# An adaLN attention block with a ternary-weight FFN: q, k, v as three fp32r products, a shorter reciprocal, bf16 transposes and a new fixed order

### What is the reference?

```python
# x: (8, 256, 512); attention block first, then the quantized FFN, added to x
scale, shift = split(cond[:, None] @ W_emb + b_emb)
xn = rms_norm(x, g_norm) * (1 + scale) + shift
q, k, v = heads(xn @ W_qkv)                      # 16 heads of 32
q, k = rms_norm(q, g_q), rms_norm(k, g_k)
attn = softmax(q @ k.T * 32 ** -0.5)
o = attn @ v
y = o + o @ W_out
# bitlinear(x, w): x rounded to 8 bits per row, w to {-1, 0, 1} by mean(|w|)
h = silu(bitlinear(y, w1)) * bitlinear(y, w3)    # hidden 1408
out = x + bitlinear(h, w2)
```

### Which lines change?

W_qkv and x_mod are each split in two fp32r parts, hi (a rounded copy) and lo (the rest), and q, k, v become hi·hi + lo·hi + hi·lo: 72 matmuls in place of 24. The reciprocal of the sums, equal along 32 partitions, is taken on one column per 32-wide block between two block transposes. y and h are rounded by writing int16, cast to bf16, and transposed in bf16. x is loaded ahead of the pack, the FFN pieces in the order 0 to 11 with the first w2 piece waiting for all splits of W_qkv; steps and banks are ordered anew.

```diff
 "sp":
-        load_pack 0 / load_x 0 / load_emb 0 / load_qkv 0 / load_emb 1 / load_qkv 1 / load_emb 2 / load_qkv 2
-        load_emb 3 / load_qkv 3 / load_ffn 8 / load_qkv 4 / load_qkv 5 / load_ffn 2 / load_out 0 / load_ffn 10
-        load_ffn 9 / load_ffn 7 / load_ffn 5 / load_ffn 1 / load_ffn 11 / load_ffn 3 / load_ffn 4 / load_ffn 0
-        load_ffn 6 / store 0 / store 1
+        load_x 0 / load_pack 0 / load_emb 0 / load_qkv 0 / load_emb 1 / load_qkv 1 / load_emb 2 / load_qkv 2
+        load_emb 3 / load_qkv 3 / load_qkv 4 / load_qkv 5 / load_ffn 0 / load_ffn 1 / load_ffn 2 / load_ffn 3
+        load_out 0 / load_ffn 4 / load_ffn 5 / load_ffn 6 / load_ffn 7 / load_ffn 8 / load_ffn 9 / load_ffn 10
+        load_ffn 11 / store 0 / store 1
 "pool":
-        eye 1 / eye 3 / round 1 / round 0 / round 4 / round 7 / round 6 / round 11
+        x_lo 0 / x_lo 1 / w_lo 5 / eye 0 / eye 3 / eye 1 / round 0 / round 2 / round 5 / round 6 / round 7
+        round 10 / round 9
 "pe":
-        turn_x 1 / turn_x 2 / turn_x 3 / turn_x 0 / qk 0 / qk 1 / qk 2 / qk_last 0 / qk_last 1 / v 0 / qk_last 2
-        v 1 / qk_last 3 / turn_qk 1 / turn_qk 0 / v 2 / scores 0 / v 3 / turn_qk 2 / scores 2 / turn_m 0
-        turn_qk 3 / scores_t 0 / scores 1 / turn_m 2 / scores 3 / total 2 / den 0 / turn_m 1 / pv 0 / scores_t 1
...
+        turn_x 1 / turn_x 3 / turn_x 0 / turn_x 2 / qk 0 / qk 2 / qk 1 / qk 3 / qk 5 / qk 4 / qk 6 / qk 7 / qk 8
+        qk_last 1 / qk_last 0 / qk_last 2 / qk_last 3 / v 0 / v 2 / v 1 / turn_qk 1 / turn_qk 0 / v 3 / scores 0
+        turn_qk 2 / total 0 / turn_qk 3 / scores 2 / turn_m 0 / scores_t 0 / scores 1 / turn_m 2 / den 0 / pv 0
+        turn_m 1 / scores 3 / scores_t 1 / proj 0 / total 1 / scores_t 2 / turn_m 3 / pv 1 / total 2 / den 1
...
 "dve": (its new start)
+        sel 0 / square_x 1 / vecs 0 / newton_x 0 / norm_x 1 / norm_x 0 / emb 0 / mod_x 0 / x_hi 0 / w_lo 0 / emb 1
+        w_hi 1 / w_lo 1 / emb 2 / mod_x 2 / x_hi 2 / x_lo 2 / emb 3 / w_lo 2 / w_lo 3 / x_lo 3 / w_hi 4 / w_hi 5
+        w_lo 4 / reduce 1 / reduce 0 / reduce 2 / newton 0 / norm 0 / norm 1 / reduce 3 / newton 1 / norm 2
...
+                    if k == first_w2:
+                        for u in range(6):
+                            sp.wait_ge(*made("w_hi", u))
+                            sp.wait_ge(*made("w_lo", u))
...
+                    act.copy(x_hi[:, k, :], x_mod[:, k, :]).then_inc(READY[name]["act"], 1)
...
+                    act.copy(w_qkv_hi[:, k, :], w_qkv_sb[:, k, :]).then_inc(READY[name]["act"], 1)
...
+                    dve.tensor_tensor(w_qkv_lo[:, k, :], w_qkv_sb[:, k, :], w_qkv_hi[:, k, :].bitcast(F32), ALU.subtract)\
+                       .then_inc(READY[name]["dve"], 1)
...
-                        ins = pe.matmul(bank[BANK[use]][:, :], x_mod[:, c, t * P:(t + 1) * P], qkv_w(2, c),
-                                        start=(c == 0), stop=(c == KC - 1))
+                    for product in range(3):
+                        pe.wait_ge(*made("w_lo" if product == 2 else "w_hi", 4 + pair))
+                        for c in (2 * pair, 2 * pair + 1):
+                            pe.wait_ge(*made("x_lo" if product == 1 else "x_hi", c))
+                            a = x_lo if product == 1 else x_hi
+                            w = w_qkv_lo if product == 2 else w_qkv_hi
+                            ins = pe.matmul(bank[BANK[use]][:, :], a[:, c, t * P:(t + 1) * P], qkv_w(w, 2, c),
...
-                    dve.reciprocal(den_inv[:, k % 2, :], bank[BANK["den", k]][:, 0:2 * P])\
+                    dve.transpose(den_inv[:, k % 2, :], bank[BANK["den", k]][:, 0:2 * P]).then_inc(den_turned, 1)
+                    dve.wait_ge(den_turned, n + 1)
+                    dve.reciprocal(den_few[:, k % 2, :], den_inv[:, k % 2, :].rearrange("p (b j) -> p b j", j=HD)[:, :, 0])\
+                       .then_inc(den_turned, 1)
+                    dve.wait_ge(den_turned, n + 2)
+                    dve.transpose(den_inv[:, k % 2, :], den_few[:, k % 2, :].unsqueeze(2).to_broadcast([P, HALF, HD]))\
                        .then_inc(empty[BANK["den", k]], 1)
...
-                    dve.tensor_scalar(h_f[:, t, lo:lo + width], h_f[:, t, lo:lo + width], h_kap[:, t:t + 1], MAGIC,
-                                      ALU.mult, ALU.add).then_inc(READY[name]["dve"], 1)
+                    if t:
+                        dve.wait_ge(*made("cast_h", c))
+                    dve.tensor_scalar(h_i[:, lo:lo + width], h_f[:, t, lo:lo + width], h_kap[:, t:t + 1], None, ALU.mult)\
+                       .then_inc(READY[name]["dve"], 1)
+                elif name == "cast_h":
...
+                    dve.tensor_copy(h_b[:, lo:lo + width], h_i[:, lo:lo + width]).then_inc(READY[name]["dve"], 1)
```

### Where does the old version spend its time?

How to read it: one execution, slowest core, us unless ns; L and a number is a source line. 1 busy time by engine, 2 the same in 40 slices (tenths; PEclk the granted TensorE clock), 3 DMA queues, 4 the chain that set the end, 5 groups by cost and what they waited for, 6 DMA issues and landing times.

```text
span 99.2 us, 1925 instructions; the slowest of 8 cores (95.8 to 99.2 us)
## 1 busy us (share of the span) xinstructions
PE 77.3 (78%) x710; PEld 45.4 (46%) x710; DVE 65.8 (66%) x139; ACT 52.6 (53%) x81; POOL 11.3 (11%) x15
## 2 busy tenths in 40 slices
PE   0000799999999999395979995997499999998660
PEld 0001544444445446374667784676235464654420
DVE  1026686063668799918399949999927898679420
ACT  5022001120447667988595589599980872983400
POOL 3000000000000300000000083794400000000000
PEclk9999999999999999999579999999859999999998
DMA  2989999899999999999971000000000000000302
GB/s 52 334 264 246 243 403 212 257 334 355 337 353 326 331 335 343 341 322 349 325 269 36 7 0 0 7 0 7 0 0 0 0 0 0 0 0 0 114 2 106
DMA packets 4025, 16.38 MB, mean 165 GB/s; under 512 B 432, under 2 KB 432, under 8 KB 3888
## 3 DMA queue, kind: packets, MB, share of 16 engines
q1 hardware_dynamic: 4016, 16.26, 51.3%
HBM read 15.74 MB, written 0.52 MB: 164 GB/s over the span
## 4 chain that ended last, share of the span: by engine, by line
PE 33%; DMA 25%; SPq 20%; issue 8%; DVE 7%; ACT 5%; ACTq 0%; DVEq 0%
DMA w_raw<-in_w 25%; SPq L325 12%; PE bank L613 9%; PE bank L601 7%; PE bank L641 5%; SPq L320 4%; PE bank L576 3%; PE bank L583 3%; PE bank L660 3%; ACT gate L463 2%; SPq L318 2%; DVE den_inv L783 2%; PE bank L649 1%; ACT h_t L475 1%; DVE h_part L862 1%
## 5 line engine op out<-in xcount | busy, mean ns | idle before, releaser
L433 ACT ACTIVATE junk<-w_raw 128x1408 int8<-128x1408 f32 (+2 forms) x9 | 12.3, 1362 | 2.7 <-DMA w_raw<-in_w 2.6
L504 PE MATMUL bank<-w_qkv_sb,x_mod 128*128 128x512 f32 x24 | 12.6, 690 | 0.6 <-DVE x_mod L723 0.6
L349 POOL TENSOR_SCALAR w_int<-w_raw,w_scale 128x1408 int16<-128x1408 f32 (+1 forms) x6 | 9.4, 1570 | 28.6 <-DVE w_scale L808 24.1
L770 DVE TENSOR_REDUCE neg_max<-bank 128x2 f32<-128x512 f32 x16 | 10.0, 678 | 2.2 <-PE bank L549 2.2
L613 PE MATMUL bank<-wout_sb,o_t 128*128 128x512 f32 x16 | 9.4, 721 | 2.0 <-issue 2.0
L641 PE MATMUL bank<-w_raw,y_t 128*128 128x512 bf16 (+1 forms) x48 | 10.0, 361 | 0.0
L419 ACT ACTIVATE probs_t<-bank 128x512 f32<-128x512 f32 x16 | 8.4, 597 | 2.9 <-PE bank L583 2.9
L492 PE MATMUL bank<-ident,x_n 128*128 128x128 f32 x8 | 1.9, 424 | 9.7 <-DVE x_n L718 9.7
L504 PEld LDWEIGHTS bank<-w_qkv_sb,x_mod 128*128 128x128 f32 x24 | 5.3, 225 | 7.6 <-issue 6.5
L446 ACT ACTIVATE w_raw<-w_int 128x1408 bf16<-128x1408 int16 (+2 forms) x5 | 6.4, 1323 | 3.2 <-DVE w_int L814 3.2
L783 DVE RECIPROCAL den_inv<-bank 128x256 f32<-128x256 f32 x4 | 6.9, 1742 | 1.8 <-PE bank L601 1.8
(11 more groups left out here) (97 smaller groups left out, 129.3 us busy)
## 6 DMA issues: line engine op xcount, KB each, us to landing
w_raw<-in_w SPq DMA_DIRECT2D x8, 704.0 KB, 25.5
w_qkv_sb<-in_w_qkv SPq DMA_DIRECT2D x6, 512.0 KB, 14.0
w_raw<-in_w SPq DMA_DIRECT2D x3, 768.0 KB, 24.4
emb_sb<-in_w_emb SPq DMA_DIRECT2D x4, 512.0 KB, 10.8
wout_sb<-in_w_out SPq DMA_DIRECT2D x1, 1024.0 KB, 22.8
x_in<-in_x SPq DMA_DIRECT2D x1, 512.0 KB, 5.5
w_raw<-in_w SPq DMA_DIRECT2D x1, 512.0 KB, 24.4
out<-x_in SPq DMA_DIRECT2D x2, 256.0 KB, 2.3
```

The costliest lines, as they stand in the source:

```text
L349: pool.tensor_scalar(int_piece(k), flat(src), w_scale[:, m:m + 1], 0.0, ALU.mult, ALU.add)\
L433: act.activation(junk[:, n % 2, 0:flat(src).shape[1]], flat(src), ACT.Abs, accum_out=abs_part[:, k:k + 1]).then_inc(READY[name]["act"], 1)
L504: pe.matmul(bank[BANK["qkv", n]][:, :], x_mod[:, k, t * P:(t + 1) * P], qkv_w(part, k), start=(k == 0), stop=False)
L770: dve.tensor_reduce(neg_max[:, g % 2, HD * r:HD * r + 2], halves(bank[BANK["scores", k]][:, :]), AX.X, ALU.max, negate=True).then_inc(empt ...
```

### How long did it take before?

| | |
|---|---|
| time, median of 2 runs | 101.88 us (101.34 to 102.42) |
| the profiled execution's own time | 100.94 us |
| its span, slowest core (1); all cores | 99.2 us; 95.8 to 99.2 us |
| busy: PE, DVE, ACT, POOL | 77.3, 65.8, 52.6, 11.3 us |
| fp32 q/k/v products (24 matmuls, each shown as two records) | from 12.3 us to about 37 us |
| DMA | 16.38 MB, about 330 GB/s until about 50 us |
| chain that ended last, largest shares | PE 33%, DMA 25%, SP queue 20%, DVE 7%, ACT 5% |

### What happened to the run time?

Change in run time: -6.2%.

The changed kernel takes 94.08 us (median of 11 runs, 93.6 to 96.8) against 100.56 us (median of 10) before: ratio 0.9375, 95% interval 0.9324 to 0.9426. The forecast was 95 us. The spans of the eight cores in the profiled execution are 90.3 to 91.7 us, against 95.8 to 99.2.

A forecast was written before the change was run, and what follows sets the result against it. The prediction took the kernel, where the change acts first, to be bound by TensorE in its fp32 products. It summed 101.9 - 4 - 2 - 1 = 95 us, 91 to 99 us in 8 of 10 cases.

The forecast's parts named there:

- The products give 4 us at the start of attention: q, k, v products: 72 fp32r products take 15.5 us, 7 us less; extra vector engine work leaves 4 us gained.
- Moving w2 to the end takes its total off the first group, so the lead is kept: First sums over a group of heads: they no longer wait for the total over w2; no size of its own.
- The short reciprocal saves at least 1 us of 1.77 in each group, and the first two stand on the path: Reciprocals in attention: at least 1 us less per group, 2 us on the path, vector engine 4 us back in all.
- the 3 us that the sum took off: The 2 and 1 us subtracted after the products' 4 us in the forecast sum 101.9 - 4 - 2 - 1.
- The FFN comes out even: FFN: bf16 saves about 0.7 us of 11 transposes' 1.49, casts cost about 0.2 us per 512 columns plus handovers: even.

### Why was the prediction right, and where its steps were wrong?

**The main cause is the new order of transfers and steps together with the short reciprocal, not the fp32r products.** With the order alone, and all three operations as before, the kernel takes 97.2 us, ratio 0.957 to the one before; with the short reciprocal alone in the old order 98.8 us, ratio 0.963; with both and the rest of the change 94.1 us, ratio 0.9375. With plain fp32 products put back it takes 94.6 us (ratio 0.931), with fp32 transposes put back 95.3 us (0.935): neither can be told from the changed kernel. The direction and the time (95 us, 91 to 99) were right, but that the time came out so close is luck: the largest term, 4 us for the products, gained nothing, and gains of the order that had no term took its place.

**"The products give 4 us at the start of attention": wrong.** The pace was right. An fp32r product takes 0.23 us (four in 0.92), near the 0.216 of bf16 that was assumed. The Trainium skill, page "FP8 and Floating Point Precision", section "TensorE Precision Notes", says that true fp32 makes 4 passes through the array; if each of three fp32r products makes one, they are three quarters of the work, and the trace is near that (0.69 us against 0.86 to 0.94, a share of 0.73 to 0.80). The products end 3.1 us earlier on core 4 (33.87 against 36.97 us), but the first scores start later (35.05 against 33.92). In the kernel before, the two sums that the first transposes need were complete early, because v's products stood behind them in the list. PE before and then after, core 4:

```profile
23.52 1.88 PE L512 MATMUL bank<-w_qkv_sb,x_mod 128*128 128x512 f32 x4
...
31.23 1.04 PE L535 MATMUL bank<-ident,qk 128*128 128x128 f32 x8
...
33.92 1.15 PE L549 MATMUL bank<-qk_t 32*128 32x256 f32 x16
```

```profile
25.76 0.40 PE L581 MATMUL bank<-w_qkv_lo,x_hi 128*128 128x512 f32 x1
...
31.45 1.04 PE L608 MATMUL bank<-ident,qk 128*128 128x128 f32 x8
...
35.05 1.15 PE L622 MATMUL bank<-qk_t 32*128 32x256 f32 x16 [1.18 <-ACT qk_t L450]
```

After the change those sums are complete near 26.1 us, before near 25.4; then follow squares, reductions and norms, and DVE starts its reductions at 26.94 us (before 26.35), when its last subtraction of W_qkv is done. The time taken off PE lay behind the chain that decides, and PE waits 1.18 us for ACT at its end.

**"Moving w2 to the end takes its total off the first group, so the lead is kept": right that the order matters, wrong about how, and given no term.** There was no lead to keep. Moving that total alone, in the kernel before, showed no gain (101.0 us at best, 103.3 in the median, against 101.6): on core 4 the first sums came 0.5 us earlier, and PE then waited 1.88 us for the vector engine one group later. Taking up the third group's sums and values ahead of the second projection step, alone, gave 1.2%. What the order also does is to bring w1 first: on core 4 its total runs at 37.0 us and POOL rounds w1 from 39.8 us. Before, no weight was rounded before 56.6 us, though the scale of w2 was there at 48.0, and all rounding and clipping stood between 56.6 and 76 us, among the exps, the scalings and y. With the rounding of w1 held back until all means are there, the changed kernel takes 102.3 us, 8 us more and so more than the order had gained: the exps of the last group then stand behind clips that wait for POOL, PE waits 5.75 us for them, and the granted clock falls. That shows that these lists do not work without the early rounding, not that it makes their gain. How much of the order's 4.3% comes from which piece of it stays open.

**"The short reciprocal saves at least 1 us of 1.77 in each group, and the first two stand on the path": wrong in the size and in the place.** It takes 1.18 us, 0.6 less, as the two block transposes cost 0.45 us each. The first two groups' savings did not reach PE in the new order: on core 4 the second projection step starts at 62.20 us with the short form and at 62.21 with the long one. Yet the long form put back costs 2.3% of the time (ratio 0.959 against 0.9375), and on core 4 the last projection step comes 2.4 us later and the first FFN product 2.6. Two savings of 0.6 us, those of the last two groups, stand ahead of that step, and the rest is that the vector engine's rounding of a weight between them is begun inside one of POOL's and takes 2.17 us in place of 0.98. On core 1 of that same execution it began just before POOL's and took 0.91 us, and that core ended at 91.7 us, no later than in the changed kernel, where the other seven had 93.5 to 95.7. Of the 3 us that the sum took off, 2.2 were measured, for a reason that the prediction did not name.

**"The FFN comes out even": wrong by about 1.5 us.** From the first FFN product to the end of the last, core 4 takes 17.9 us against 19.4. With the order alone it is 18.4, so the new lists give 1 us there, and fp32 transposes put back cost 0.5 to 0.7 us (cores 2 and 5). The cast cost 0.29 us per 512 columns, not 0.2.

**What the slowest core adds.** The time is that of the slowest core, and in the profiled execution of the kernel before two cores were behind the rest (99.2 and 98.9 us against 95.8 to 97.4). Their third or fourth projection step ran slowly after PE had waited 2 us; the window around it on core 1 of the kernel before (columns: us, PE, PEld, DVE, ACT, POOL busy, granted clock, DMA share, GB/s):

```profile
70.00:78.00 8.00, 7.10 (x19) 3.15 (x20) 5.58 (x10) 4.66 (x5) 1.12 (x1) 0.79 0.00 0
```

In the changed kernel no core's projection is slowed. So 6.5 us of time, but 5.6 on core 4, which kept its clock in both.

### What carries over to other kernels?

Before a faster product is given a gain, find the one result that the next stage waits for: if it was already served early by the order of the list, the saved time goes to whatever stands behind it. When engines work through fixed lists, put side work (here the rounding of weights) where its data can be ready earliest, and take its inputs' transfers in that order (what this gains by itself was not isolated here); a piece of an order moved alone can cost what it gains. Price a short operation by what it makes the next ones meet or miss, and not by its duration alone: here a delay of 0.6 us put a rounding on the vector engine inside one on POOL and cost 1.2 us more.

### What did the runs show of the hardware that was not expected?

- DVE's rounding of 1536 fp32 columns to int16 takes 0.98 to 1.02 us alone and up to 2.19 us when it is begun inside one of POOL's roundings; of 1408 columns 0.94 and 2.05 us; a clip of 1408 int16 columns 0.52 us, and 0.63 to 1.68 us beside POOL. Begun just before POOL's (63.35 against 63.41 us), DVE's rounding took 0.91 us. POOL's two roundings took 3.76 to 3.78 us in either case, against 3.07 where DVE's fits in the gap before them. The Trainium skill, page "SBUF — State Buffer", section "Who interferes with whom", says that DVE and GpSimd share one pair of SBUF ports, held for a whole instruction, and that copies, casts and tensor_scalar can take it; the trace agrees.
- On core 1 the first 12 fp32r products ran at 0.43 to 0.47 us each and those from 18.3 us on at 0.23, while the granted clock of both stretches is given as 1.00. The trace does not show why.
- After a wait of 2.01 us of PE ahead of the third projection, the projections of 2 of 8 cores ran slowly in the kernel before (3.60 us for one that takes 1.96), and those of 7 of 8 cores in the kernel with the w2 total moved; after 0.89 us (short reciprocal alone) those of none, though on cores 0 and 4 of that kernel the first sums took 1.94 us for 1.08. After 5.75 us (rounding of w1 held back) the values right behind the wait took 1.93 to 1.94 us for 1.08 on all 8 cores, and on 4 of them the projection after that was slow too. On core 1 of the kernel before the granted clock was 0.79 over the 8 us around it, between its levels of 1.0 (2.4 GHz) and half that (1.2 GHz). The Trainium skill, page "TensorE: Matmul & The Clock Gate", section "What's actually happening", names these two states and says that an idle engine falls to the lower; these runs agree with that, but the same wait of 2 us did it on some cores only.
- The reciprocal of 256 columns takes 1.74 us and of 8 columns 0.20 us, while a block transpose of 256 columns takes 0.45 us, out of PSUM as well as from eight columns read 32 times each.
